# Who squares the gated values: moving sixteen chunk squares per tile from ScalarE to GpSimd

### What does this kernel compute?

```python
zxbcdt = u @ W_in
z = zxbcdt[..., :DI]                                  # DI = 2048
xBC = silu(causal_dwconv(zxbcdt[..., DI:DI+CONV_DIM], conv_w, conv_b))
...
y = ssd(x * dt[..., None], A * dt, Bh, Ch)            # 32 heads of 64
y = y.reshape(b, l, DI)
y = y * silu(z)                                       # the gated values
mu = mean(y, -1)
var = mean((y - mu)**2, -1)
y = (y - mu) * rsqrt(var + EPS) * norm_w + norm_b
return y @ W_out
```

### Which lines change?

GpSimd takes the 64 squares over, as a product of the chunk with itself, at the same steps of its own list; ScalarE's list loses them. On GpSimd they stand behind the halo copies of the step (`pool_conv`), behind the parts of dt and of the cumulated decay where a step has them, and, for chunks 14 and 15, behind the DMA issues of `pool_elhs`.

```diff
-    def act_ysq(e, t, j):
-        e.wait_ge(s["yg"], t * 16 + j + 1)
-        e.activation(out=zslot(t, j), in_=yb[:, j * 512:(j + 1) * 512],
-                     func=AF.Square).then_inc(s["ysqz"], 1)
...
@@ act_mixer
-                    if j >= 2:
-                        act_ysq(e, t, j - 2)
                 if n < 4:
                     act_conv(e, n, 17)
-                act_ysq(e, t, 14)
-                act_ysq(e, t, 15)
             if n < 4:
                 act_sbc(e, n, 0)
...
+    def pool_ysq(e, t, j):
+        e.wait_ge(s["yg"], t * 16 + j + 1)
+        y = yb[:, j * 512:(j + 1) * 512]
+        e.tensor_tensor(out=zslot(t, j), in0=y, in1=y, op=OP.mult).then_inc(s["ysqz"], 1)
...
@@ pool_mixer
                     if n < 3 and j >= 14:
                         pool_acum(e, n + 1, j - 14, n * 18 + 2 + j)
+                    if j >= 2:
+                        pool_ysq(e, t, j - 2)
                 if n < 4:
                     pool_elhs(e, n)
+                pool_ysq(e, t, 14)
+                pool_ysq(e, t, 15)
```

### What does the profiler show before the change?

One profiled execution on the slowest core, in us unless ns is written; L12 is line 12 of the kernel. 1 busy time (PEld: TensorE's weight loads), 2 busy tenths in 40 slices (PEclk: granted clock), 3 DMA queues, 4 the chain that ended last, 5 costly groups with the idle time before them and its releaser, 6 DMA issues.

```text
span 1755.6 us, 25351 instructions; the slowest of 8 cores (1743.0 to 1755.6 us)
## 1 busy us (share of the span) xinstructions
PE 1479.6 (84%) x7459; PEld 653.8 (37%) x7459; DVE 961.5 (55%) x1316; ACT 824.7 (47%) x1210; POOL 360.4 (21%) x487
## 2 busy tenths in 40 slices
PE   1577899999987647789899989989882888999998
PEld 0122334334433213334444444444331333444443
DVE  4875767585687732447535743753742254333355
ACT  1035444335454335558626853863612454545452
POOL 0100001111223115542551382145010000000000
PEclk9588999999998868899999999999995899999999
DMA  5755445776764344323363345335147131110035
GB/s 161 229 172 120 96 121 122 154 140 131 180 203 169 132 139 113 101 82 93 101 206 103 93 139 162 100 96 190 58 138 237 39 120 48 51 70 1 1 121 191
DMA packets 94298, 216.14 MB, mean 123 GB/s; under 512 B 12836, under 2 KB 22472, under 8 KB 92200
## 3 DMA queue, kind: packets, MB, share of 16 engines
q1 hardware_dynamic: 77144, 156.33, 29.6%
q0 software_dynamic: 15424, 56.40, 12.0%
q10 hardware_dynamic: 1600, 1.80, 0.5%
HBM read 183.66 MB, written 53.87 MB: 135 GB/s over the span
## 4 chain that ended last, share of the span: by engine, by line
PE 68%; DVE 10%; issue 8%; DMA 8%; ACT 3%; POOL 2%; SPq 1%; DVEq 1%; ACTq 0%; POOLq 0%
PE ps L447 32%; PE ps L524 13%; PE ps L675 5%; PE ps L535 3%; PE ps L403 2%; PE ps L645 2%; PE ps L359 1%; PE ps L596 1%; PE ps L597 1%; DMA xh<-xin 1%; PE ps L365 1%; DMA wi<-winb 1%; PE ps L379 1%; DMA xh<-out 1%; DMA ybuf<-lbr 1%
## 5 line engine op out<-in xcount | busy, mean ns | idle before, releaser
L447 PE MATMUL ps<-hb,wbuf 128*128 128x512 bf16 x1536 | 370.3, 401 | 54.6 <-DVE hb L780 35.9
L447 PE MATMUL ps<-ybuf,wbuf 128*128 128x512 bf16 x1536 | 347.8, 384 | 18.7 <-DVE hb L893 10.0
L524 PE MATMUL ps<-hb,wi 128*128 128x512 bf16 x1120 | 270.3, 390 | 34.2 <-DMA wi<-winb 23.4
L447 PEld LDWEIGHTS ps<-hb,wbuf 128*128 128x128 bf16 x1536 | 152.7, 102 | 266.3 <-issue 111.9
L447 PEld LDWEIGHTS ps<-ybuf,wbuf 128*128 128x128 bf16 x1536 | 150.7, 99 | 207.4 <-issue 34.9
L1249 ACT ACTIVATE ybuf<-ps,bc_sb 128x512 bf16<-128x512 f32 x192 | 128.5, 683 | 189.2 <-PE ps L447 189.2
L893 DVE SCALAR_TENSOR_TENSOR hb<-ps,bc_sb,hb 128x512 bf16<-128x512 f32 x192 | 140.8, 746 | 110.8 <-PE ps L447 110.3
L524 PEld LDWEIGHTS ps<-hb,wi 128*128 128x128 bf16 x1120 | 110.0, 100 | 172.9 <-issue 54.0
L1266 ACT ACTIVATE ybuf<-ybuf,lnb_sb,lnw_sb 128x512 bf16<-128x512 bf16 x192 | 137.9, 800 | 0.3
L878 DVE TENSOR_TENSOR sqb<-ybuf 128x2048 bf16<-128x2048 bf16 x48 | 60.4, 1277 | 138.4 <-ACT ybuf L1249 138.4
L675 PE MATMUL ps<-yb,wo 128*128 128x512 bf16 x512 | 114.6, 379 | 0.0
(11 more groups left out here) (169 smaller groups left out, 2088.0 us busy)
## 6 DMA issues: line engine op xcount, KB each, us to landing
wi<-winb SPq DMA_DIRECT2D x140, 256.0 KB, 2.9
qi<-wqt SPq DMA_DIRECT2D x48, 512.0 KB, 8.8
xh<-xin SPq DMA_DIRECT2D x16, 1024.0 KB, 10.5
wo<-woutb SPq DMA_DIRECT2D x64, 256.0 KB, 4.1
xh<-out SPq DMA_DIRECT2D x16, 1024.0 KB, 8.6
out<-xh POOLq DMA_DIRECT2D x14, 1024.0 KB, 5.7
wdq<-wbuf POOLq DMA_DIRECT2D x48, 256.0 KB, 6.6
wbuf<-wdq SPq DMA_DIRECT2D x48, 256.0 KB, 7.3
```

The costliest lines, as they stand in the source:

```text
L447: mm = e.matmul(out=bank(G % 3), lhsT=wtile(w, dc)[:, och * 128:och * 128 + 128], rhs=hchunk(dc, t) if which == 1 else ychunk(n, dc), star ...
L524: mm = e.matmul(out=ubank(u), lhsT=wslot(u)[:, dc * 128:(dc + 1) * 128], rhs=hchunk(dc, t), start=dc == 0, stop=dc == 7)
```

### What were the times without the change?

| | |
|---|---|
| time, median of 3 runs | 1756.91 us (1756.32 to 1759.55) |
| the profiled execution: its own time, and its span | 1757.17 us, 1755.6 us |
| TensorE matmuls busy | 1479.6 us (84%) |
| VectorE busy | 961.5 us (55%) |
| ScalarE busy | 824.7 us (47%) |
| GpSimd busy | 360.4 us (21%) |
| the chain that ended last | PE 68%, DVE 10%, issue 8%, DMA 8%, ACT 3%, POOL 2% |

### Did it help?

Faster: a run takes 0.72% less time than it did.

The changed kernel takes 1744.22 us (median of 4 runs, 1743.91 to 1744.95) against 1756.62 us for the kernel before on the same chip: a ratio of 0.9928 (95% interval 0.9911 to 0.9945), or 12.4 us off. 5.4 us had been forecast. The time lies inside the predicted range by only 0.2 us, and the gain is more than double the forecast one.

A forecast was written before the change was run, and what follows sets the result against it. TensorE was taken to bound the first three head loops, ScalarE their close, VectorE the last tile's loop. Gain 10.2 less loss 4.5 gave 5.7 us off 1756.9, or 1751; predicted 1751.5 us, range 1744 to 1761.

The forecast's parts named there:

- The main cause: Close of the first three head loops: ScalarE's silu comes about 3.4 us earlier per tile, 10.2 us gained.
- the price on VectorE: Last tile's loop, bound by VectorE: GpSimd's work slows each gating product, 16 x 0.28 = 4.5 us lost.
- the loops before the last: First three head loops: VectorE has slack beside TensorE, so no loss was counted there.
- The slower outcome: All 64 steps: squares slow a VectorE product, passed to TensorE, 18 us against 10, about 1765 us; slower had chance 0.24.
- GpSimd's square: Each square on GpSimd: about 0.9 us, estimated from a quarter of 3612 ns for 2048 elements.

### Why was the prediction right in its mechanism and wrong in its size?

- **The main cause, right.** The forecast said that the close of a head loop was worth 3.4 us for each of the three tiles that have a next one: ScalarE's list stood still for the last gated chunks (2.2 us of waiting and two squares of 0.63 us), ahead of casts and a silu that TensorE needed before the third gate projection of the next tile. That is what the change removes, and with it the 3.3 us for which TensorE stood idle. From the last convolution to that projection 9.45, 9.52 and 9.81 us became 6.02, 6.51 and 7.03, which is 9.2 us for three tiles against 10.2 forecast. It was the order and not the load: with all squares left on ScalarE and only the last two of a tile put behind the silus, the kernel took 1744.63 us, as much as the change gives; with 14 squares of a tile on GpSimd and these two left in their old place it was 0.2% slower than before.

- **The step that failed: the price on VectorE.** The forecast read that VectorE's gating product took 704 ns beside a busy GpSimd and 426 ns beside an idle one, and charged 0.28 us for each of the last tile's 16 steps, 4.5 us. That loop in fact took 43.3 us before and 42.9 after. The 704 ns was a mean of only three products: one of 1.24 us, which came up 0.2 us into a GpSimd subtraction of 1.16 us, one of 0.45 us, which met the end of another, and one of 0.42 us, beside which GpSimd was idle. It was no price per product. What a product pays depends on who began first. In the last tile the square begins while another VectorE product runs (the mask on the decays), so GpSimd waits (1.35 us instead of 1.04), and while VectorE then does two operations that read PSUM and one SBUF operand, the square gets done. When each of the last tile's squares was done twice, so that the second one was running as the gating product came up, the product took 713 ns instead of 426 and the loop 4.0 us more. The Trainium skill, page "SBUF — State Buffer", section "Who interferes with whom", says it in a sentence: "Issue order, not op shape, decides who blocks." The traces agree on both sides, with 1.35 us for the waiting square and 713 ns for the waiting product. For the loops before the last, the forecast counted nothing on VectorE. That was nearly right: at one place, the close of the third loop, a VectorE product that TensorE needed took 1.77 us beside a square instead of 0.68, and TensorE waited 0.5 us for it. By the records that product began 0.16 us ahead of the square and was the longer one all the same, so recorded starts that close do not tell who was first.

- **The term that was missing: TensorE's clock.** The forecast took the third gate projection for 1.89 us, from the one row that it had read, and had no term for its becoming shorter. That row was the exception. Over eight cores and three tiles the projection took 2.6 to 3.4 us in all other 23 cases, since TensorE's granted clock had fallen during the 3.3 us of idle time ahead of it (0.58 and 0.54 in two windows of the kernel before, 1.00 in the one that was read). With the idle time gone it takes 1.72 us, another 4.3 us. With the kernel before left as it was but for 12 matmuls in that idle time, whose result nobody reads, it took 1.72 us as well, and the kernel 1752.49 us, a ratio of 0.9964.

- **A cost that was not counted.** The forecast saw GpSimd's squares only as a load for VectorE. They also stand in GpSimd's own order, ahead of the halo copy (the columns carried over from the tile before) that the last convolution needs: in step 14 GpSimd is at the cumulated decay when the copy is due, and a square of 1.42 us comes in between. The last convolution came 1.4 and 0.6 us later in the first two tiles; the third has no cumulated decay there. In the second tile the wait cost clock besides: TensorE had stood idle for 1.6 us ahead of the convolution, and on six of the eight cores the first gate projection behind it took 2.1 to 2.8 us instead of 1.73 (a granted clock of 0.50 in a window on core 7). The kernel with only the order on ScalarE changed pays neither this nor the wait on VectorE, and its first three loops are 1.1, 1.3 and 0.3 us shorter than the changed kernel's.

- **The sum.** The forecast's sum was 10.2 - 4.5 = 5.7 us (the time it named, 1751.5 us, is 5.4 us off). The parts measure 9.2 (close) + 4.3 (clock) - 2.0 (late convolution) + 0.4 (last tile) = 11.9 us, and the kernel gained 12.4. So the two large misses are the price on VectorE, 4.9 us, and the clock, 4.3 us; both lie on the same side, and the late convolution took part of them back. The slower outcome, 18 us passed on by VectorE in all 64 steps, did not happen. GpSimd's square, forecast at 0.9 us, took 1.04 us alone and 1.35 us under the mask.

### What carries over to other kernels?

In an engine that works through its list in order, look for an operation that waits for the end of a stage and stands ahead of operations that could run already: here the waits were 2.2 us and the two operations 1.3 us. Moving the operation down the list can be enough, and it gives no other engine more to do; here two squares of a tile moved by a few places on ScalarE gave as much as 64 squares moved to GpSimd. Before a mean is taken as a price, look at the single rows in it, and at the same row on the other cores.

### What did the runs show of the hardware?

- An idle time of 3.3 us on TensorE cost 1.2 to 1.6 us more (medians of the cores) in the eight matmuls that followed, most of which ran at 0.43 us each, the 1.2 GHz level, and not at 0.22. In one of 24 cases the clock stayed at 1.00 after the same idle time. The wait at a loop's close was so paid for nearly one and a half times. Twelve matmuls put into it kept the eight at 1.72 us.
- A bf16 product on GpSimd with two SBUF operands (128 x 512) took 1.04 us, and 1.35 us when it began under VectorE's mask, which has two SBUF operands as well and did not become longer (0.68 us). Begun first, the same product held VectorE's gating product up by 0.29 us, and a 128 x 512 product of another line (L1088) took 1.77 us beside it, not 0.68. VectorE's operations that read PSUM and one SBUF operand stayed at 0.68 us beside it.
